# Relative values and heads by pairs of batches instead of halves of positions, three of four steps among the units

### What does this kernel compute?

```python
# x, ctx: (4, 256, 128); 16 heads of 8
def attn(x):                                   # relative positions, clipped at 32
    Q, K, V = heads(x @ Wq.T), heads(x @ Wk.T), heads(x @ Wv.T)
    scores = (einsum("bihd,bjhd->bhij", Q, K) + einsum("bihd,ijd->bhij", Q, rel_k)) / sqrt(8)
    attn = softmax(scores)
    ctx = einsum("bhij,bjhd->bihd", attn, V) + einsum("bhij,ijd->bihd", attn, rel_v)
    return ctx.reshape(B, S, D) @ Wo.T + b_o
x = layernorm(x + attn(x))
x = layernorm(x + xattn(x, ctx_1024, ctx_1024, mask))   # one head of 128
x = layernorm(x + ffn(x))                      # 128 -> 512, 512 -> 512, 512 -> 512, 512 -> 128
```

### What was edited?

The relative values of a tile are made for two batches at a time, over all positions, and not for half of the positions of all batches. So one such pair can start when 8 units of its tile are done. The pairs of tile 0 and the first one of tile 1 are now made at units 9, 17 and 25, and VectorE finishes their heads at units 12, 20 and 28; the second pair of tile 1 stays after the units. The norm of tile 0 moves from unit 29 to 24, its transposition from 31 to 27, and the cross queries of tile 0 from behind the units to unit 29. `relc` and `relt` are half as large and have a place of their own.

```diff
@@ -76,13 +76,13 @@
 
 
 REL_FIRST = 2
-RV_AT = {17: (0, 0), 18: (0, 1)}
+RV_AT = {9: (0, 0), 17: (0, 1), 25: (1, 0)}
 PAIRS = [("rel", n) for n in range(2 * REL_GROUPS)]
 for _q in range(UNITS):
     PAIRS.append(("unit", _q))
     if _q in RV_AT:
         PAIRS.append(("rv", 2 * RV_AT[_q][0] + RV_AT[_q][1]))
-PAIRS += [("rv", 2), ("rv", 3)]
+PAIRS += [("rv", 3)]
 
 
 def bank_of(what, n):
@@ -130,14 +130,13 @@
         nm_rest = sb("nm_rest", [2 * H, 2, P])
         mt = sb("mt", [2 * H, 3, 2, NP, B], BF16)
         cpat = sb("cpat", [P, S // 2])
+        relc = sb("relc", [P, 2 * H, 32])
+        relt = sb("relt", [P, 2 * H, 32])
         x2T = sb("x2T", [P, 2, TOK], F32R)
 
 
         with ExitStack() as life:
             q_st = sb("q_st", [P, 2, 2, H, NP, B], BF16, stack=life)
-        with ExitStack() as life:
-            relc = sb("relc", [P, BH, 32], stack=life)
-            relt = sb("relt", [P, BH, 32], stack=life)
         hid1 = sb("hid1", [P, 2, 2, NO, 512], F32R)
 
 
@@ -505,16 +504,14 @@
                               con[:, SEL:SEL + K4 * VC], start=True, stop=True)
                 last.then_inc(pv_turned, 1)
 
-            def relative_values(f, half):
-                if half == 0:
-                    pe.wait_ge(exp_near, B * G * (f + 1))
-                    pe.wait_ge(border_kept, B * G * (f + 1))
-                    if f == 0:
-                        pe.wait_ge(slide_centred, 2)
-                pair_free("rv", 2 * f + half)
-                bank = bank_of("rv", 2 * f + half)
-                for e in range(4):
-                    kk = 4 * half + e
+            def relative_values(f, pair):
+                pe.wait_ge(exp_near, B * G * f + 2 * G * (pair + 1))
+                pe.wait_ge(border_kept, B * G * f + 2 * G * (pair + 1))
+                if f == 0 and pair == 0:
+                    pe.wait_ge(slide_centred, 2)
+                pair_free("rv", 2 * f + pair)
+                bank = bank_of("rv", 2 * f + pair)
+                for kk in range(8):
                     for border in range(2):
                         for g in range(4):
                             ip, k = g // 2, 32 * (g % 2) + 4 * kk
@@ -524,13 +521,15 @@
                             u = SLIDE_MID - 2 * (k + 3) - ip + (0, (P, -P)[f])[border]
                             p = Rx[f][:, :, ip, k - EXTRA[f]:k - EXTRA[f] + 4] if border else \
                                 R[f][:, :, ip * NP + k:ip * NP + k + 4]
-                            last = mm(ps[32 * g:32 * g + 32, bank + e // 2, e % 2 * 256:e % 2 * 256 + 256],
-                                      slide[:, u % 2, u // 2 * DK:(u // 2 + 4) * DK], p, start=(border == 0), stop=(border == bordering))
+                            last = mm(ps[32 * g:32 * g + 32, bank + kk // 4, kk % 4 * P:(kk % 4 + 1) * P],
+                                      slide[:, u % 2, u // 2 * DK:(u // 2 + 4) * DK],
+                                      p.rearrange("p (h b) i -> p b h i", b=B)[:, 2 * pair:2 * pair + 2],
+                                      start=(border == 0), stop=(border == bordering))
                 last.then_inc(relv_ready, 1)
 
             def turn_heads(f):
 
-                pe.wait_ge(catt_done, f + 1)
+                pe.wait_ge(catt_done, 2 * f + 2)
                 for b in range(B):
                     last = turn(ps[:, BANKS[f][1], b * P:(b + 1) * P],
                                 catt[:, f, b * H:(b + 1) * H, :].rearrange("p h d -> p (h d)"), ident)
@@ -667,20 +666,20 @@
                     values(q - 1)
                 if q in RV_AT:
                     relative_values(*RV_AT[q])
-                if q == 25:
+                if q == 21:
                     turn_heads(0)
+                if q == 23:
+                    attention_out(0)
                 if q == 27:
-                    attention_out(0)
-                if q == 31:
                     turn_x(0, 0)
+                if q == 29:
+                    cross_q(0)
             values(UNITS - 1)
-            cross_q(0)
             turn_values(2 * B - 1)
             pe.wait_ge(pv_kept, 2 * B)
             cross_scores(0)
-            relative_values(1, 0)
+            relative_values(1, 1)
             turn_probabilities(0)
-            relative_values(1, 1)
             cross_values(0)
             cross_out(0)
             turn_heads(1)
@@ -785,13 +784,13 @@
                 act.wait_ge(pv_done, G * (n + 1))
                 run(pvc[:], ps[:, 7, :], ACT.Copy).then_inc(pv_copied, 1)
 
-            def copy_relative_values(f, half):
-                act.wait_ge(relv_ready, 2 * f + half + 1)
-                if f == 1:
-                    act.wait_ge(relv_turned, 1)
-                bank = bank_of("rv", 2 * f + half)
-                run(relc[:, :, 16 * half:16 * half + 16].rearrange("p m (n i) -> p m n i", n=4),
-                    ps[:, bank:bank + 2, :].rearrange("p t (u m i) -> p m (t u) i", u=2, i=4),
+            def copy_relative_values(f, pair):
+                act.wait_ge(relv_ready, 2 * f + pair + 1)
+                if f or pair:
+                    act.wait_ge(relv_turned, 2 * f + pair)
+                bank = bank_of("rv", 2 * f + pair)
+                run(relc[:].rearrange("p m (n i) -> p m n i", n=8),
+                    ps[:, bank:bank + 2, :].rearrange("p t (u m i) -> p m (t u) i", u=4, i=4),
                     ACT.Copy).then_inc(relv_copied, 1)
 
             def copy_half(to, f, bank, ready, count, done, bias=None):
@@ -857,15 +856,16 @@
                     copy_values(q // G - 1)
                 if q in RV_AT:
                     copy_relative_values(*RV_AT[q])
-                if q == 25:
+                if q == 21:
                     copy_heads(0)
+                if q == 27:
+                    copy_x(0, 0)
+                if q == 29:
+                    copy_q(0)
             copy_values(2 * B - 1)
-            copy_x(0, 0)
-            copy_q(0)
             cross_exp(0)
-            copy_relative_values(1, 0)
+            copy_relative_values(1, 1)
             copy_probabilities(0)
-            copy_relative_values(1, 1)
             copy_context(0)
             copy_heads(1)
             copy_x(1, 0)
@@ -986,9 +986,9 @@
                 keep_border(q)
                 if q == 2:
                     centre_slide()
+                if q == 19:
+                    first_residual()
                 if q == 24:
-                    first_residual()
-                if q == 29:
                     reciprocal_deviation(0, 0)
 
             turn_mask(0)
@@ -1095,22 +1095,19 @@
                 v.tensor_copy(pvs[:, n // B, n % B * H:(n % B + 1) * H, :],
                               ps[:, 7, 0:H * VC].rearrange("p (h c) -> p h c", c=VC)).then_inc(pv_kept, 1)
 
-            def heads_out(f):
-                dve.wait_ge(relv_copied, 2 * f + 2)
-                v.transpose(relt[:].rearrange("p m i -> p (m i)"),
-                            relc[:].rearrange("p m i -> p (m i)")).then_inc(relv_turned, 1)
-                dve.wait_ge(relv_turned, f + 1)
-                dve.wait_ge(pv_kept, B * (f + 1))
-                there = catt[:, f].rearrange("p (b h) d -> p b h d", b=B)
-                held = pvs[:, f, :, 0:DK].rearrange("p (b h) d -> p b h d", b=B)
+            def heads_out(f, pair):
+                two = slice(2 * H * pair, 2 * H * (pair + 1))
+                dve.wait_ge(relv_copied, 2 * f + pair + 1)
+                v.transpose(relt[:].rearrange("p m i -> p (m i)"), relc[:].rearrange("p m i -> p (m i)")).then_inc(relv_turned, 1)
+                dve.wait_ge(relv_turned, 2 * f + pair + 1)
+                dve.wait_ge(pv_kept, B * f + 2 * pair + 2)
+                there = catt[:, f, two]
+                held = pvs[:, f, two, 0:DK]
                 for i in range(4):
-                    one = relt[:].rearrange("p (h b) (i d) -> p b h i d", b=B, i=4)[:, :, :, 3 - i, :]
-                    for b in range(B):
-                        last = v.scalar_tensor_tensor(there[:, b], one[:, b], col(ROUND + i),
-                                                      (held if i == 0 else there)[:, b], ALU.mult, ALU.add)
-                    settle(last)
-                settle(v.reciprocal(lsum[:, f], pvs[:, f, :, DK]))
-                v.tensor_tensor(catt[:, f], catt[:, f], lsum[:, f, :].unsqueeze(2).to_broadcast([P, BH, DK]),
+                    one = relt[:].rearrange("p m (i d) -> p m i d", i=4)[:, :, 3 - i, :]
+                    settle(v.scalar_tensor_tensor(there, one, col(ROUND + i), held if i == 0 else there, ALU.mult, ALU.add))
+                settle(v.reciprocal(lsum[:, f, two], pvs[:, f, two, DK]))
+                v.tensor_tensor(there, there, lsum[:, f, two].unsqueeze(2).to_broadcast([P, 2 * H, DK]),
                                 ALU.mult).then_inc(catt_done, 1)
 
             def moments(layer, f):
@@ -1205,18 +1202,22 @@
                     keep_values(q // G - 1)
                 if q + AHEAD < UNITS:
```

(14 more changed lines are left out.)

### Where does the old version spend its time?

The page is one execution under the profiler, slowest core; times in us unless marked ns, Lnnn a source line. Parts: engine busy times, 40 slices in busy tenths (PEclk is TensorE's granted clock), DMA queues, the critical chain, the costliest instruction groups (busy, mean ns, idle before and its releaser), DMA issues.

```text
span 277.1 us, 5257 instructions
## 1 busy us (share of the span) xinstructions
PE 225.5 (81%) x2160; PEld 172.6 (62%) x2160; DVE 182.8 (66%) x395; ACT 114.9 (41%) x177; POOL 60.5 (22%) x108
## 2 busy tenths in 40 slices
PE   2966888886999998898629879717768999999992
PEld 1555666664787866566517646515446778888882
DVE  6991688887999984124874816597799763735304
ACT  1574356552463555356415444302325514441120
POOL 6033022220530331001401370232520020000202
PEclk9977799997799999799958788965879999999997
DMA  5799795001000001013000056300000000000101
GB/s 161 228 280 247 217 276 163 2 2 28 2 5 2 0 2 32 2 26 128 0 2 0 2 183 198 114 0 0 1 1 2 0 0 2 0 0 0 40 0 38
DMA packets 11720, 16.54 MB, mean 60 GB/s; under 512 B 1433, under 2 KB 8857, under 8 KB 11289
## 3 DMA queue, kind: packets, MB, share of 16 engines
q1 hardware_dynamic: 11696, 16.22, 19.7%
HBM read 12.34 MB, written 3.87 MB: 59 GB/s over the span
## 4 chain that ended last, share of the span: by engine, by line
PE 48%; DVE 32%; DMA 6%; SPq 4%; issue 4%; ACT 3%; POOL 2%; POOLq 0%; DVEq 0%
PE ps L626 16%; DVE mq L1067 9%; PE ps L478 6%; PE ps L527 4%; PE ps L611 4%; PE ps L497 4%; DVE catt L1109 4%; DMA k_st<-k_way 3%; DVE R L1090 3%; DVE mr L1070 3%; PE ps L452 3%; DVE q_st L1023 3%; PE ps L637 2%; PE ps L504 2%; DMA q_st<-m_way 2%
## 5 line engine op out<-in xcount | busy, mean ns | idle before, releaser
L1067 DVE TENSOR_REDUCE mq<-ps 128x2 f32<-128x512 f32 x64 | 41.1, 684 | 11.2 <-PE ps L452 11.0
L626 PE MATMUL ps<-hid,w_upper 128*128 128x512 f32 x128 | 40.0, 394 | 0.8 <-DVE w_lower L1176 0.8
L478 PE MATMUL ps<-q_st,k_st 128*128 128x128 bf16 x256 | 34.8, 292 | 2.7 <-DMA q_st<-m_way 2.7
L478 PEld LDWEIGHTS ps<-q_st,k_st 128*128 128x128 bf16 x256 | 25.8, 113 | 9.7 <-issue 5.5
L778 ACT ACTIVATE poth<-ps 128x512 f32<-128x512 f32 x32 | 18.9, 592 | 27.9 <-DVE ps L1087 27.4
L626 PEld LDWEIGHTS ps<-hid,w_upper 128*128 128x128 f32 x128 | 23.6, 188 | 6.1 <-issue 1.2
L452 PE MATMUL ps<-k_st,q_st 128*64 128x256 bf16 x256 | 24.1, 309 | 2.6 <-DMA k_st<-k_way 2.3
L626 PE MATMUL ps<-hid,w_lower 128*128 128x512 f32 x64 | 24.9, 390 | 0.0
L1087 DVE TENSOR_TENSOR ps<-ps,Rx 128x128 f32<-128x128 f32 x32 | 9.5, 296 | 23.2 <-PE ps L478 23.2
L1090 DVE TENSOR_TENSOR R<-ps,R 128x512 f32<-128x512 f32 x32 | 22.1, 690 | 3.5 <-PE ps L478 3.4
L497 PE MATMUL ps<-R,vw 128*32 128x128 f32 x256 | 15.0, 310 | 9.5 <-DVE pvs L1095 9.1
(11 more groups left out here) (133 smaller groups left out, 412.3 us busy)
## 6 DMA issues: line engine op xcount, KB each, us to landing
k_st<-k_way SPq DMA_DIRECT2D x4, 512.0 KB, 5.5
w_whole<-in_h SPq DMA_DIRECT2D x2, 1024.0 KB, 8.2
q_st<-q_way SPq DMA_DIRECT2D x4, 256.0 KB, 5.1
k_st<-k_way SPq DMA_DIRECT2D x4, 256.0 KB, 6.7
q_way<-q_part SPq DMA_DIRECT2D x4, 192.0 KB, 4.7
k_way<-k_part SPq DMA_DIRECT2D x2, 384.0 KB, 4.1
slide<-in_relv SPq DMA_DIRECT2D x1, 768.0 KB, 8.8
xT_sb<-in_xT SPq DMA_DIRECT2D x2, 256.0 KB, 3.5
```

Source lines behind the costliest of these rows:

```text
L478: last = mm(ps[:, at, k * P:(k + 1) * P], k_st[:, b // 2, h, b % 2, jh * P:(jh + 1) * P], queries(f, b, h), start=True, stop=True)
L626: last = mm(ps[:, BANKS[f][o], :], w_part[m][:, c:c + P], hid[f][:, layer, a, k, :], start=(k == 0 and n == 0), stop=(k == NO - 1 and n == 2))
L1067: v.tensor_reduce(mq[:, at, h:h + 2], ps[:, n % 2, :].rearrange("p (h j) -> p h j", h=2), AX.X, ALU.max).then_inc(nat_read, 1)
```

### What were the times without the change?

| what | value |
|---|---|
| time, median of 3 runs | 276.48 us |
| the profiled execution's own time | 278.87 us |
| its span | 277.1 us |
| TensorE busy (PE) | 225.5 us, 81% |
| VectorE busy (DVE) | 182.8 us, 66% |
| ScalarE busy (ACT) | 114.9 us, 41% |
| GpSimd busy (POOL) | 60.5 us, 22% |
| the four calls of `relative_values` on TensorE | 2.89, 3.45, 3.58, 1.91 us |
| granted clock, 133.7 to 144 us / 175 to 192 us | 0.68 / 0.70 |

### What was predicted before the run?

TensorE was taken to bound the units, at about 1.6 us each, and VectorE's heads the stretch after them. The tail's -9.5 us and the units' +3 us gave -6.5 off 276.5: 270.0 us, range 266.5 to 273.5.

### Faster or slower?

Run time went up by 0.96%.

The changed kernel takes 279.19 us (median of 8 runs, 277.93 to 280.85), the kernel before 276.88 us (8 runs, 276.13 to 279.45). The ratio is 1.0096, with a 95% interval of 1.0067 to 1.0124: 0.9% slower. The forecast was 270.0 us, with 266.5 to 273.5.

A forecast was written before the change was run, and what follows sets the result against it.

The forecast's parts named there:

- its sum for the units, +3 us: Among the units: pairs +2.5, shorter holes -1, transposition and cross queries 1.5, so the last unit ends about 3 us later.
- The stops: Among the units: VectorE's three 4.2 us chunks idle TensorE about 6 us together, against one 7.1 us hole: -1 us.
- the three pairs: Among the units: three pairs cost TensorE 8.7 us at full clock, against 6.3 for two halves: about +2.5 us.
- Behind the units: After the last unit: one pair, shorter heads and earlier cross scores start the cross residual at about T + 14.5, 9.5 us less.
- The block at unit 12 falls into the wait for the shift rows: At unit 12: tile 1's shift-row wait covers this chunk's stop; the other chunks each idle TensorE some 2.6 us.
- The clock, which I count as nothing: Among the units: shorter holes may keep TensorE's clock up; counted as nothing in the sum.
- The norm's stall only moves: Among the units: the norm's stall moves with the norm to its earlier place, with no time added for it.
- The other side: Three chunks and unit 9's pair stall units +4.2 us apiece, lower clock after: +14 us, 281 us; slower given 0.03.

### Why was the prediction wrong?

The forecast was 270.0 us (266.5 to 273.5), 6.5 us less than before, from 9.5 us less behind the units and 3 us more among them. Measured were 279.2 us, 2.3 us more than before.

**Main cause.** Among the 32 units of the self-attention TensorE is the engine that sets the pace (1.6 us a unit), and VectorE finishes the heads there in three blocks of 4.2 us. Each block stops TensorE for 2.9 to 3.0 us, and TensorE's clock is at half behind it (0.50 and 0.55). With the same work cut into pieces of one to three instructions a unit, and nothing left out, the changed kernel took 268.3 us in place of 279.2; with the work left out it took the same. So the work costs 10.9 us by coming in blocks. By the traces 8.3 us of that lie among the units from the first block on; for 1.2 us ahead of it and 1.6 us behind the cross residual no run shows that the blocks are the reason. In the kernel before, leaving out the one block of heads saved only 6.0 us (276.6 to 270.6 us). The change thus pays 4.9 us more for blocks than the kernel before, of which the stretches that the blocks can reach show 2.5 us (8.9 and 6.4), about the 2.3 us that it loses. By the medians it is 2.4 us faster without the blocks (270.6 to 268.3 us; 4 runs each, with intervals that overlap).

The step of the forecast that failed is its sum for the units, +3 us: the last unit ended 7.6 us later (0.7 us of it ahead of unit 0). The stops came to +1.7 us and not -1, the three pairs to +3.1 us over the two halves (9.5 and 6.3 us) and not +2.5, and the slower clock, which cutting the blocks in pieces showed at 2.3 us of TensorE's busy time among the units, stood in it at nothing.

**Behind the units: right in kind, 1.4 us too large.** The forecast was that the cross residual starts 9.5 us sooner after the last unit, as TensorE does one pair there in place of two halves, VectorE half the heads, and the cross scores come sooner. It starts 8.1 us sooner (24.0 to 15.9 us). The cross scores started 3.0 us after the last unit, where I had counted on 2.1 (3.5 before): the values turned just ahead of them took 1.94 us at half clock, and 1.10 us at full clock earlier in the kernel. The scores took 3.78 us at half clock, where they take 1.99 us at full clock (3.65 us before, so this was no new loss). The heads took 4.8 us, where I had 4.2.

**"The block at unit 12 falls into the wait for the shift rows": wrong.** In the kernel before, from 101.8 to 109.1 us, TensorE is busy for 6.1 of 7.3 us: the wait is filled with units 12 to 15, and only 1.2 us are free:

```profile
101.80:109.10 7.30, 6.12 (x89) 4.54 (x82) 3.33 (x8) 4.58 (x9) 2.84 (x8) 1.00 0.12 29
```

The block there stopped TensorE for 2.86 us, the others for 3.03 and 2.95 us. I had put all three together at about 6 us, 1 us less than the old stop; they were 8.8 us, 1.7 us more. With the products of unit 12 moved to unit 20, in one larger block, TensorE stopped for 6.58 us once and the kernel took 279.1 us, the same by the medians. The place at unit 12 gave nothing.

**"The clock, which I count as nothing": wrong, and of the other sign.** I had priced the pairs at full clock and hoped that shorter stops would keep it up. Behind a stop of 2.86 us the granted clock was 0.50 for 4.3 us. The pairs at units 9 and 17 did run at full clock (2.62 us each, less than the 2.9 I had priced), but the pair at unit 25 took 4.22 us and the cross queries 2.01 us, where they take 2.61 and 1.12 us at full clock. Of the time saved by cutting the blocks in pieces, 6.1 us among the units were idle time of TensorE, and 2.3 us came from the same matmuls running faster. The Trainium skill, in "TensorE: Matmul & The Clock Gate", Part 1, says "the default state is throttled, and activity releases the throttle", and that the clock has two levels, 1.2 and 2.4 GHz. The trace agrees on the two levels: in the changed kernel 0.50 from 110.4 to 114.7 us and 1.00 from 120.4 to 123.2 us; the shares between belong to stretches in which it changed. On what releases the half clock no run here is a test.

**"The norm's stall only moves": wrong.** With the norm at its old units 29 and 30 and the cross queries behind the units again, the kernel took 273.3 us (median of three), 5.9 us under the changed kernel. By its trace the pair at unit 25, the cross queries and the cross scores took 4.3 us less together, with the same matmuls, at full clock in place of half. The norm at unit 24 stands right ahead of that pair, but its place alone does not set the clock: with the heads in pieces and the norm still at unit 24 the pair took 2.61 us, and with the heads left out 4.28 us. Which of the moved parts cost the time stays open.

**The pair of tile 1 at unit 25 does not pay.** Put back behind the units with its heads, the kernel took 274.0 and 270.5 us, 5.2 and 8.7 us under the changed one. Its trace, of an execution of 277.3 us, has 5.6 us less up to the last unit for 4.0 us more behind it, and so does not show where the rest went. The savings of these runs are not to be added up (10.9, 5.9 and 5.2 to 8.7 us): no run makes two of these edits at once, and each may take away some of the same slow time.

**The other side, as I had written it, was right in kind and close in its total, but not in its size.** It said that blocks and the pair at unit 9 stall the units in full (4.2 us each) and that the clock is lower behind each, +14 us in all and 281 us. A block stopped TensorE for 2.9 us and not 4.2, and the last unit ended 7.6 us later and not 14. The pair at unit 9 did cost its full 2.6 us, as both engines are full there. I gave a slower kernel a chance of 3%. The profile had the price of a stop in it: 0.68 of the clock around the old block of heads, and 1.08 us for a unit's values behind it in place of 0.57:

```profile
130.48 0.57 PE ps L497 x16
...
143.80 1.08 PE ps L497 x16
```

What stays open: the traces show 0.5 us of the 2.3 us between the medians, as the profiled execution of before is 2.0 us above its median. The 0.7 us that the changed kernel is later at its first unit lie ahead of what the change moves; at that point other executions of the same code range from 67.5 to 68.6 us, so it is not put down to the change. The diff also sets `dynamic_dma_scratch_size=1024`, which every run of the changed kernel kept; no run tests it alone.

### What carries over to other kernels?

Work moved off a tail into a loop is nearly free only in pieces that fit what its engine has to spare in each round. Here that was some 0.6 us of 1.6 (an estimate: VectorE's two additions take about 1.0 us of a unit). Most pieces took about 0.6 us, the transposes 1.2 us and one pair of products 2.5 us, and the largest stop of TensorE among the units was 1.37 us. The same work cost 10.9 us more in blocks of 4.2 us. Price a stop of TensorE with the slow matmuls behind it as well, from a place in the same profile where it has just stopped, and give a long group of matmuls two prices: the same pair took 2.6 us in some of these kernels and up to 4.3 us in others.

### What did the runs show of the hardware?

The same 80 matmul instructions of 128 columns took 2.61 us at a granted clock of 1.00 and 4.22 us at mostly 0.50: a factor of 1.6 and not 2, with a clock of 0.50 up to 148.5 us and 0.85 after that. The four cross scores took 1.99 and 3.78 us, a factor of 1.9.

The clock also fell where no stop was long. Ahead of the pair at unit 25 of the changed kernel TensorE stood idle for no more than 0.91 us at once, 1.0 us in all from 143.0 to 145.1 us, and the granted clock was 0.50 from 145.6 us on. In the kernel with the norm put back the stops there were 0.34 and 0.49 us, and the clock stayed at 1.00 through the pair. But the stops right ahead do not decide it alone: with the heads in pieces they were 0.34 and 0.91 us, as in the changed kernel, and the clock was 1.00 through the pair (2.61 us); with the heads left out they were the same again, and the clock was 0.61 (4.28 us). So what makes this fall stays open. I had looked for the half clock behind the long stops alone.
